# Moving one weight subtraction from GpSimd to VectorE, and one group of the second step from whole to split, in a three-layer CIN kernel

### What does this kernel compute?

```python
h = x
for i in range(3):
    Wr = Ws[i].reshape(39, h.shape[1], 128)
    out = relu(einsum('bfd,bgd,fgs->bsd', x, h, Wr) + bs[i][None, :, None])
    if i != 2:
        h, direct = out[:, :64], out[:, 64:]
    else:
        direct = out
    outs.append(direct)
return sum(concatenate(outs, axis=1), axis=-1)
```

### Which lines change?

The order of step 0 has 15P ahead of 17W and its group 8 as P where it was W. The subtraction for the last tile of layer 1 goes from GpSimd, where it stood ahead of the large one and was waited for, to VectorE, ahead of the product at position 8 of step 0. ScalarE splits the weights of layer 1 behind the third relu of the first block where it did so ahead of it. One load of `xwide` waits for the whole groups ahead of position 8.

```diff
@@ -43,14 +43,14 @@
 SCHEDULE = "111112100122221001212222"
 
 
-ORDER_0 = "11W 13W 10W 12V 16P 14W 17W 15P 18W 19V 00W 01P 02W 03S"
+ORDER_0 = "11W 13W 10W 12V 16P 14W 15P 17W 18P 19V 00W 01P 02W 03S"
 ORDER_1 = ("22W 27W 20W 21W 10P 11W 23P 12P 13W 24V 14P 25P 00V 01P 02W 15P 03S 16V 17P 18P 19V 26P "
            "28P 29V")
 XREP_AT_0, SQUARE_AT_0, SQUARE_LOW_AT_0 = 9, 10, 12
 XREP_AT_1, SQUARE_AT_1, SQUARE_LOW_AT_1 = 9, 10, 14
 RELU0_AT_1 = 4
 SPLIT2_AT_1 = 0
-UNDER2_AT = (1, 6)
+UNDER1_AT, UNDER2_AT = (0, 8), (1, 6)
 WHOLE_RING, RAW_RING, HI_RING, LO_RING = 4, 4, 6, 4 
 V_LAG = 2
 WARM = 12
@@ -366,7 +366,7 @@
             sp.wait_ge(*made_all(0, 0))
             load_first(2, xfirst_in, range(0, T0))
             sp.wait_ge(w1_lo_made, 2)
-            sp.wait_ge(whole_used, before("W", 0, 9))
+            sp.wait_ge(whole_used, before("W", 0, 8))
             for g in range(G12 - 2, G12):
                 load_wide(1, 1, g)
             sp.wait_ge(square_lo_made, 1)
@@ -496,6 +496,8 @@
                 for pos, (layer, g, kind) in enumerate(order(j)):
                     while late and (kind == "V" or pos > late[0][0]):
                         subtract(*late.pop(0)[1:])
+                    if isinstance(j, int) and (j, pos) == UNDER1_AT:
+                        split_under(1, w1_lo_made, len(SPLIT0) + 1)
                     if isinstance(j, int) and (j, pos) == UNDER2_AT:
                         split_under(2, w2_lo_made, len(SPLIT0) + 2)
                     if pos == SUM1_AT and not (isinstance(j, int) and j < 1):
@@ -601,14 +603,6 @@
 
             for i, (a, ts) in enumerate(SPLIT0[:-1]):
                 split(w0_of(ts), a, len(ts), 128, i + 1).then_inc(w_lo_made, 1)
-
-
-            n = SPLIT_COUNT[1] - 1
-            pool.wait_ge(w_hi_made, len(SPLIT0) + 1)
-            pool.wait_ge(w_lo_made, len(SPLIT0) - 1)
-            nc.gpsimd.tensor_tensor(w_hi[HALF:, SPLIT_FROM[1] + n, :], stage[1][HALF:, n, :],
-                                    w_hi[HALF:, SPLIT_FROM[1] + n, :].bitcast(F32), ALU.subtract).then_inc(w1_lo_made, 1)
-            pool.wait_ge(w1_lo_made, 1)
             split_layer(1, len(SPLIT0) + 1).then_inc(w1_lo_made, 1)
             step(-1, 1)
             for par in range(2):
@@ -774,9 +768,6 @@
                 a = acc[0]
                 relu(h[0][0:HALF, :], a[0:HALF, :], 0, slice(0, HALF)).then_inc(h_ready[0], 1)
                 relu(h[0][HALF:, :], a[0:HALF, :], 0, slice(0, HALF)).then_inc(h_ready[0], 1)
-                if isinstance(j, int) and j < 0:
-
-                    split_layer(1)
                 relu(direct[HALF:, half, :], a[HALF:, :], 0, slice(HALF, SIZE)).then_inc(acc_read[0], 1)
 
             def relu1(j, half):
@@ -842,6 +833,7 @@
                 split(w0_of(ts), a, len(ts), 128)
             act.wait_ge(bias_in, 16)
             relu0(-1, 0)
+            split_layer(1)
             step(-1, 1)
             for par in range(2):
                 step(0, par)
```

### What did one profiled run look like?

How to read it: one execution, slowest core, us unless ns; L and a number is a source line. 1 busy time by engine, 2 the same in 40 slices (tenths; PEclk the granted TensorE clock), 3 DMA queues, 4 the chain that set the end, 5 groups by cost and what they waited for, 6 DMA issues and landing times.

```text
span 560.9 us, 7920 instructions
## 1 busy us (share of the span) xinstructions
PE 550.7 (98%) x2037; PEld 381.6 (68%) x2037; DVE 532.6 (95%) x487; ACT 385.8 (69%) x443; POOL 507.3 (90%) x225
## 2 busy tenths in 40 slices
PE   6999999999999999999999999999999999999997
PEld 3555767777677777767776677777767676776765
DVE  5779999999999999999999999999999999999975
ACT  1475685877758586686777758587686777758563
POOL 1567999999999999999999999999999999999995
PEclk9999999999999999999999999999999999999999
DMA  8999836649195583937649195573927649163001
GB/s 325 412 411 412 348 106 233 255 139 378 47 332 193 168 321 95 343 124 246 247 147 370 41 331 188 187 299 95 360 106 244 264 142 359 52 219 105 1 1 39
DMA packets 29844, 121.76 MB, mean 217 GB/s; under 512 B 3584, under 2 KB 3712, under 8 KB 27776
## 3 DMA queue, kind: packets, MB, share of 16 engines
q1 hardware_dynamic: 29824, 121.52, 59.0%
HBM read 120.98 MB, written 0.52 MB: 217 GB/s over the span
## 4 chain that ended last, share of the span: by engine, by line
PE 82%; DMA 4%; POOL 4%; issue 4%; DVE 3%; SPq 1%; ACT 1%; POOLq 0%; DVEq 0%
PE acc L642 82%; POOL z_lo L309 4%; DMA xwide<-w 3%; DMA xwide<-x 1%; DVE z_whole L454 1%; SPq L318 1%; DVE z_raw L454 1%; DVE z_lo L309 0%; DVE z_psum L454 0%; ACT h L733 0%; POOL squares L578 0%; ACT z_hi L730 0%; DVE sums L486 0%; DVE sums L470 0%; SPq L345 0%
## 5 line engine op out<-in xcount | busy, mean ns | idle before, releaser
L309 POOL TENSOR_TENSOR z_lo<-z_raw,z_hi 128x1024 fp32r<-128x1024 f32 x201 | 476.4, 2408 | 29.2 <-ACT z_hi L730 28.6
L730 ACT CAST z_hi<-z_raw 128x1024 fp32r<-128x1024 f32 x201 | 207.7, 1047 | 90.6 <-DVE z_raw L454 85.3
L454 DVE TENSOR_TENSOR z_raw<-h,xwide 128x1024 f32<-128x1024 f32 x186 | 222.1, 1215 | 3.3 <-ACT h L733 3.3
L642 PE MATMUL acc<-z_hi,w_hi 128*128 128x512 f32 x558 | 201.4, 442 | 0.4 <-POOL w_lo L594 0.4
L642 PE MATMUL acc<-z_lo,w_hi 128*128 128x512 f32 x558 | 176.7, 398 | 1.8 <-POOL z_lo L309 1.5
L642 PE MATMUL acc<-z_hi,w_lo 128*128 128x512 f32 x526 | 167.9, 395 | 0.0
L642 PEld LDWEIGHTS acc<-z_hi,w_hi 128*128 128x128 f32 x558 | 105.0, 188 | 54.2 <-issue 34.0
L642 PEld LDWEIGHTS acc<-z_lo,w_hi 128*128 128x128 f32 x558 | 102.7, 187 | 32.2 <-POOL z_lo L309 8.7
L642 PE MATMUL acc<-z_whole,w_whole 128*128 128x512 f32 x256 | 120.0, 592 | 0.5 <-DVE z_whole L454 0.5
L642 PEld LDWEIGHTS acc<-z_hi,w_lo 128*128 128x128 f32 x526 | 98.7, 188 | 23.9
L309 DVE TENSOR_TENSOR z_lo<-z_psum,z_hi 128x1024 fp32r<-128x1024 f32 x78 | 94.9, 1217 | 1.9 <-ACT z_hi L730 1.1
(11 more groups left out here) (36 smaller groups left out, 163.3 us busy)
## 6 DMA issues: line engine op xcount, KB each, us to landing
xwide<-x SPq DMA_DIRECT2D x160, 512.0 KB, 5.0
xfirst<-x SPq DMA_DIRECT2D x14, 1792.0 KB, 8.9
xfirst<-x SPq DMA_DIRECT2D x16, 256.0 KB, 9.0
xfirst<-x SPq DMA_DIRECT2D x4, 512.0 KB, 11.5
xwide<-w SPq DMA_DIRECT2D x2, 1024.0 KB, 14.0
xfirst<-x SPq DMA_DIRECT2D x2, 768.0 KB, 10.0
w_whole<-w_whole SPq DMA_DIRECT2D x2, 256.0 KB, 12.7
z_raw<-w0c SPq DMA_DIRECT2D x1, 384.0 KB, 6.8
```

The lines of the kernel that those rows point to most:

```text
L309: return eng.tensor_tensor(lo[:, 0:n, :], z[:, 0:n, :], hi[:, 0:n, :].bitcast(F32), ALU.subtract)
L454: nc.vector.tensor_tensor(dst, in0, in1, ALU.mult).then_inc(made[kind], 1)
L642: return nc.tensor.matmul(dst, weights, z[0:rows, t - G * g, :], start=first and first_g and t == G * g, stop=final and t == TILES[layer] - 1)
L730: nc.scalar.copy(z_hi[0:rows, slot("PV", pair, par, pos, HI_RING), 0:n, :], src).then_inc(hi_made, 1)
```

### How long did it take before?

| | |
|---|---|
| median of 3 runs | 564.63 us (562.64 to 564.91) |
| profiled execution | 562.64 us, span 560.9 us |
| TensorE (PE) busy | 550.7 us, 98% |
| VectorE (DVE) busy | 532.6 us, 95% |
| GpSimd (POOL) busy | 507.3 us, 90% |
| ScalarE (ACT) busy | 385.8 us, 69% |
| chain that ended last | PE 82%, DMA 4%, POOL 4%, issue 4%, DVE 3% |

### What did the forecast say?

The prediction took TensorE to bound the kernel. It summed 3.5 us of added gap, less 0.3 for the cheaper split group and 1.0 of later idle, to 2.2 us slower, or 566.8 us, range 565.0 to 570.0.

### Did it help?

The kernel now needs 0.96% more time.

The changed kernel takes 569.75 us (median of 6 runs, 567.89 to 571.07), the one before beside it 564.62 us (562.59 to 564.91). The ratio is 1.0096, with a 95% interval of 1.007 to 1.0121: slower by about 5.1 us. The two profiled executions took 568.57 and 562.64 us, with spans of 566.7 and 560.9 us.

A forecast was written before the change was run, and what follows sets the result against it.

The forecast's parts named there:

- the most likely class (within 0.5%): Whole kernel: time within 0.5% of the kernel before, chance 0.60; slower by over 0.5% had 0.36, faster 0.04.
- The main cause: Step 0, ahead of 12V: TensorE waits for VectorE's small subtraction, needed at position 3 but issued at 8; 3.5 us more gap.
- GpSimd's large subtraction would end about where it did: Start of step 0: GpSimd's large layer 1 weight subtraction still ends near 23.8 us, after ScalarE's relu and cast.
- the 0.3 us that the fourth split group gives back: Group 18P on TensorE: split takes about 1.5 us where a whole group takes 1.88, giving back 0.3 us.
- The arrival of VectorE at the small subtraction: Step 0 on VectorE: it first makes 14W, 15P and 17W, so it gets there at about 27.25 us.
- the length of the small subtraction: Step 0 on VectorE: begun at about 27.25 us, it ends at about 27.5, making TensorE's gap 3.9 us.
- the clock: After TensorE's gap of nearly 4 us: a lower granted clock might add some microseconds, up to 570 us; not priced.
- The slack: TensorE's later idle time absorbs 1.0 us of the delay; called not sure, since relus behind late groups move.
- The 0.90 us of idle time between 65 and 75 us: TensorE's idle between 65 and 75 us, counted as absorbing delay, with perhaps 0.2 us around it.

### Why the prediction had the direction and place right and the size wrong

The forecast was 566.8 us, 2.2 us slower, in a range of 565.0 to 570.0; measured were 569.75 us, 5.1 us slower. The range held the time, but the loss was more than twice the one forecast, and the most likely class (within 0.5%) was the wrong one.

**The main cause, and it was foreseen:** the small weight subtraction (64 rows of the last layer 1 tile) went to VectorE ahead of its product at position 8 of step 0 (counted from 0), while TensorE needs the result at position 3, ahead of the group 12V. TensorE, which is never idle from 95 to 540 us, stood still for 6.19 us where it had waited 0.38. With that one subtraction put back on GpSimd, and all else of the change kept, the kernel took 562.40 to 562.72 us in 3 runs and 564.75 to 565.32 us in 7; the kernel before, in the same session, took 562.21 to 562.97 us in 11 and 564.58 to 565.00 us in 9. So the new order of the groups, the fourth split group and the later cast together cost or gain nothing measurable. That GpSimd's large subtraction would end about where it did was right too (forecast 23.8 us, traced 23.65). So was the 0.3 us that the fourth split group gives back: from 14W to the first group of layer 0 TensorE took 7.39 us after 7.71. The two durations that the forecast took it from, 1.88 and about 1.5 us, differ by 0.4, so the exact size owes something to luck.

**The arrival of VectorE at the small subtraction, right:** forecast at about 27.25 us, traced at 27.07, behind the products for 14W, 15P and 17W.

**The step that failed: the length of the small subtraction, taken as about 0.25 us, with a gap of 3.9 us.** It took 2.48 us, and the gap was 6.19. Both its inputs are in SBUF, and GpSimd's subtraction for the group 15P, recorded as beginning 0.01 us before it, ended at 29.40 us; the small one ended right behind, at 29.55. When GpSimd was made to wait until VectorE was done, the same instruction took 0.29 us and TensorE's gap was 4.00 us, close to the forecast. When the subtraction was put ahead of VectorE's product for 12V, beside GpSimd's 4.24 us one, it took 3.55 us. VectorE's products, which have one input (`h`) in PSUM, kept their 1.22 us beside GpSimd. The Trainium skill, "SBUF — State Buffer", section "Who interferes with whom", says this: a VectorE instruction with two SBUF inputs contends with a GpSimd one that reads SBUF, the port pair that they share is an exclusive lock, and the order of issue decides which of them is blocked. The traces agree (2.48 and 3.55 us against 0.29).

**The step that was left out of the sum: the clock.** The forecast named the lower clock as a risk and put it at nothing in the sum. After the 6.19 us gap the granted clock was 0.51 from 30 to 35 us, the level of 1.2 GHz, and the first two split groups took 5.28 us instead of 2.94, 2.3 us more. Even the gap of 4.00 us lowers it: with both small subtractions kept apart from GpSimd the kernel took 565.69 us, and with 18 dummy matmuls in the gap besides 564.44 us, 1.25 us less; the granted clock from 30 to 35 us was 0.78 without them and 1.00 with them. The 2.3 us behind the gap of 6.19 us are read from the trace; that gap was not filled in a run of its own. The Trainium skill, "TensorE: Matmul & The Clock Gate", section "What's actually happening", names 1.2 and 2.4 GHz as the two levels and idleness as what lowers the clock; the 0.51, and the 1.00 with the gap filled, agree.

**The slack, somewhat undersized:** forecast was that 1.0 us comes back in later idle time. In the trace TensorE is 7.56 us late at the start of step 1 and 5.8 us at the end, so about 1.8 us came back. The 0.90 us of idle time between 65 and 75 us, which the forecast counted on, is gone; from the start of step 1 to 95 us the recorded idle time fell from 1.23 to 0.80 us only. Where the rest came back isn't shown.

The loss can be told in three steps, from the lower group of runs of the kernel before (about 562.5 us) to the profiled run of the changed kernel (568.57 us); in both, layer 2's small subtraction is short. The late position without contention and without the lower clock, 564.44 - 562.5 = 1.9 us, in which whatever the two holds on GpSimd cost is included. The lower clock behind a 4.00 us gap, 565.69 - 564.44 = 1.25 us. GpSimd's hold on the small subtraction, with the longer time at the lower clock that follows, 568.57 - 565.69 = 2.9 us. As each step starts where the last one ended, their sum of 6.1 us is the whole difference by construction and checks nothing; what each run isolates is one step. The forecast's 2.2 us was thus close for the first step alone. The medians differ by 5.1 us and not by 6 because that of the kernel before, 564.62 us, lies in the upper of its two groups of runs.

### What carries over to other kernels?

Before moving an instruction to another in-order engine, compare the position at which it is issued there with the position at which its result is waited for. When moving small SBUF-only work to VectorE, look at what GpSimd runs at that moment: the cost can be the rest of GpSimd's instruction, not its own (2.2 and 3.3 us here). A gap of TensorE should be priced with the stretch at the lower clock behind it: here 1.25 us of the kernel's time behind a gap of 4.0 us, which dummy matmuls in the gap got back, and 2.3 us in the trace behind one of 6.2 us. The run times don't always show this price: with the small subtraction placed early, beside GpSimd's large one, TensorE waited 2.83 us and the clock fell too, but a run at a mean clock of 1.000 took 568.22 us and one at 0.997 took 568.19.

### What was not expected of the hardware?

Two instructions that start level can make the run time fall into groups. The kernel before has a second small subtraction on VectorE, for layer 2, that starts level with a GpSimd instruction. Its profile, of a run of 562.64 us, has (timeline)

```profile
45.19 2.54 POOL L309 TENSOR_TENSOR z_lo<-z_raw,z_hi 128x1024 fp32r<-128x1024 f32 x1 [2.45 <-ACT z_hi L730]
45.20 0.29 DVE L517 TENSOR_TENSOR w_hi<-xwide,w_hi 64x128 fp32r<-64x128 f32 x1
```

and the kernel with the small subtraction of layer 1 back on GpSimd, in a run of 564.75 us,

```profile
45.22 2.37 POOL L309 TENSOR_TENSOR z_lo<-z_raw,z_hi 128x1024 fp32r<-128x1024 f32 x1 [2.43 <-ACT z_hi L728]
45.22 2.51 DVE L517 TENSOR_TENSOR w_hi<-xwide,w_hi 64x128 fp32r<-64x128 f32 x1
```

In the first VectorE needs 0.29 us and GpSimd is stretched by 0.17 us; in the second VectorE needs 2.51 us. That the first is a case of VectorE coming first and the second of GpSimd coming first is inferred from these durations: the recorded starts, within 0.01 us of each other in both, don't tell them apart. The runs of the kernel before lie at 562.2 to 563.0 or at 564.6 to 565.1 us and nowhere between, 2.3 us apart. In the changed kernel both small subtractions start level with GpSimd, and its runs spread from 567.89 to 571.07 us; its one trace has the one of layer 1 long (2.48 us) and that of layer 2 short (0.29 us), and which of them varies from run to run isn't shown. With GpSimd made to wait for both small subtractions the spread in 10 runs was 565.32 to 566.77 us, and 563.97 to 564.66 us with TensorE's gap filled with dummy matmuls too.

What spread is left there goes with the clock: of the 10 runs without the dummy matmuls eight took 565.3 to 565.8 us at a mean granted clock of 0.996 to 0.997, and two 566.7 and 566.8 us at 0.994. So the same gap of TensorE seems to cost 1 us more in some runs than in others; only one of these runs, one of the eight, was traced.
